# A decoder layer on eight cores: self-attention scores as 32-row products, row sums on VectorE, and a new order of fills

**Trace summary.** The page is one execution under the profiler, slowest core; times in us unless marked ns, Lnnn a source line. Parts: engine busy times, 40 slices in busy tenths (PEclk is TensorE's granted clock), DMA queues, the critical chain, the costliest instruction groups (busy, mean ns, idle before and its releaser), DMA issues.

```text
span 257.2 us, 6391 instructions; the slowest of 8 cores (252.3 to 257.2 us)
## 1 busy us (share of the span) xinstructions
PE 226.3 (88%) x2567; PEld 173.5 (67%) x2567; DVE 174.3 (68%) x314; ACT 150.9 (59%) x369; POOL 129.8 (50%) x133
## 2 busy tenths in 40 slices
PE   7497799999999799898898966898879698999994
PEld 3385347555585566575565645797769598999994
DVE  2748489585452656868786887676635894999633
ACT  2767897994462166787967877569533460943000
POOL 5098806603162023565655554446699208218682
PEclk9889799999999999999999999599999799999999
DMA  6999663302997992019917990000577068670001
GB/s 145 312 276 357 237 232 118 115 0 53 122 334 107 121 262 108 3 33 121 300 50 105 190 363 11 3 0 3 97 212 313 9 117 317 223 293 0 3 0 64
DMA packets 11752, 36.83 MB, mean 143 GB/s; under 512 B 5506, under 2 KB 6274, under 8 KB 8778
## 3 DMA queue, kind: packets, MB, share of 16 engines
q1 hardware_dynamic: 11724, 36.44, 52.8%
HBM read 30.96 MB, written 0.42 MB: 122 GB/s over the span
## 4 chain that ended last, share of the span: by engine, by line
PE 59%; ACT 11%; DVE 10%; DMA 9%; issue 4%; SPq 3%; POOL 2%; ACTq 0%; DVEq 0%; POOLq 0%
PE psum L1215 45%; DMA raw<-ctx 7%; PE psum L1414 3%; DVE negm L1072 3%; PE psum L1421 3%; ACT P_hi L822 2%; DMA QS<-qx_hi 2%; ACT P L823 2%; PE psum L1464 2%; PE psum L1261 2%; POOL P_lo L595 2%; ACT ew_hi L642 2%; PE psum L1438 2%; DVE ew_lo L856 1%; ACT probs L718 1%
## 5 line engine op out<-in xcount | busy, mean ns | idle before, releaser
L595 POOL TENSOR_TENSOR P_lo<-P,P_hi 128x400 f16<-128x400 f32 (+1 forms) x48 | 45.7, 953 | 52.1 <-ACT P L823 51.8
L1215 PE MATMUL psum<-nT_lo,ew_hi 128*128 128x100 f16 (+1 forms) x368 | 69.0, 228 | 1.0 <-issue 1.0
L1215 PE MATMUL psum<-nT_hi,ew_hi 128*128 128x100 f16 (+1 forms) x368 | 68.9, 228 | 0.5 <-DVE gateT L1007 0.5
L1215 PE MATMUL psum<-nT_hi,ew_lo 128*128 128x100 f16 (+1 forms) x368 | 68.9, 228 | 0.0
L856 DVE SCALAR_TENSOR_TENSOR ew_lo<-raw,ew_hi 128x512 f16<-128x512 f32 x64 | 49.3, 809 | 9.5 <-ACT ew_hi L642 9.4
L642 ACT ACTIVATE ew_hi<-raw 128x512 f16<-128x512 f32 x64 | 37.5, 628 | 17.1 <-DMA raw<-expert_w 11.6
L609 POOL TENSOR_TENSOR acc<-acc,tmp 128x800 f32<-128x800 f32 (+1 forms) x15 | 25.0, 1665 | 26.4 <-DVE tmp L969 24.7
L1215 PEld LDWEIGHTS psum<-nT_hi,ew_lo 128*128 128x128 f16 x368 | 37.0, 101 | 1.1 <-issue 1.1
L1215 PEld LDWEIGHTS psum<-nT_hi,ew_hi 128*128 128x128 f16 x368 | 37.1, 101 | 0.7 <-DVE gateT L1007 0.6
L1215 PEld LDWEIGHTS psum<-nT_lo,ew_hi 128*128 128x128 f16 x368 | 37.0, 100 | 0.1
L1072 DVE TENSOR_REDUCE negm<-psum 100x1 f32<-100x722 f32 x32 | 29.0, 906 | 9.5 <-PE psum L1414 9.2
(11 more groups left out here) (157 smaller groups left out, 506.2 us busy)
## 6 DMA issues: line engine op xcount, KB each, us to landing
raw<-expert_w SPq DMA_DIRECT2D x16, 1024.0 KB, 13.0
raw<-xqkv_w SPq DMA_DIRECT2D x3, 1024.0 KB, 9.7
raw<-ctx SPq DMA_DIRECT2D x4, 722.0 KB, 9.0
KS<-k_hi SPq DMA_DIRECT2D x8, 361.0 KB, 6.8
raw<-qkv_w SPq DMA_DIRECT2D x2, 1024.0 KB, 12.0
KS<-k_lo SPq DMA_DIRECT2D x4, 361.0 KB, 9.9
raw<-qkv_w SPq DMA_DIRECT2D x2, 512.0 KB, 7.1
raw<-out_w SPq DMA_DIRECT2D x1, 1024.0 KB, 6.2
```

Source lines behind the costliest of these rows:

```text
L595: pool.tensor_tensor(P_lo[r][0:m, 0:HB * T], P32[r][0:m, :], P_hi[r][0:m, 0:HB * T], ALU.subtract).then_inc(p_los, 1)
L1215: mm = pe.matmul(dst, a, b, start=(n == 0), stop=(n == 3 * KD - 1), skip_group_check=parts > 1)
```

**Timings so far.**

- time, median of 3 runs: 259.9 us (259.16 to 265.87)
- the profiled execution's own time: 258.97 us
- its span on the slowest core (core 6): 257.2 us
- spans of the eight cores: 252.3 to 257.2 us
- moved by DMA, 12.9 to 32.2 us (three of the page's 40 slices): 276, 357, 237 GB/s
- PE busy: 226.3 us (88%)
- VectorE (DVE) busy: 174.3 us (68%)
- ScalarE (ACT) busy: 150.9 us (59%)
- GpSimd (POOL) busy: 129.8 us (50%)
- granted TensorE clock, mean, core 6: 0.967

**Computes.**

```python
q, k, v = (qkv[0], qkv[1], qkv[2])        # x: 16 x 100 x 512, 16 heads of 32
logits = jnp.einsum('bhqd,bhkd->bhqk', q, k) / SCALE
dist = jnp.abs(pos[None, :] - pos[:, None])
alpha = jax.nn.softplus(decay_alpha)
logits = logits - alpha[:, None, None] * dist[None]
attn = jax.nn.softmax(logits, axis=-1)
out = jnp.einsum('bhqk,bhkd->bhqd', attn, v)
...
x = x + _L0_attn_ref(_layernorm(x, axis=-1), ...)
x = x + _L0_xattn_ref(_layernorm(x, axis=-1), ctx_1024, ...)   # keys and values from 722 context rows
x = x + _L0_ffn_ref(_layernorm(x, axis=-1), ...)               # 16 experts of 512 x 512, top 6
```

**Change tried.** The keys are stored without zeros (`kT`), and each head's scores are a product of their own over 32 rows, the four heads of a block in four row strips and four banks. ScalarE evacuates all keys. The exponentials give no sums any more; VectorE sums the probabilities by a reduction. A part's exponentials are divided into two runs of four heads, with an evacuation between them. The maxima are separate steps, behind the low halves of the key weights. Both value products follow the first scores. The fills are one unit each nearly throughout, and one more unit is made before cross-attention. GpSimd writes the decay in 4 instructions where it had 16. Of the bias rows only those of the values are loaded early.

```diff
 DEALT = [
-    ("M0", 2, [("K", 4, 0), ("K", 4, 1)]),
-    ("M4", 1, [("K", 5, 0)]),
-    ((0, 0), 2, [("K", 5, 1), ("V", 1, 0), ("K", 6, 0), ("K", 6, 1), ("K", 7, 0), ("K", 7, 1)]),
-    ((2, 0), 3, [("V", 1, 1), ("V", 1, 2), ("V", 1, 3), ("V", 1, 4), ("V", 1, 5)]), ((4, 3), KD, [("X", 0)]),
+    ("M0", 2, [("K", 4, 1), ("K", 5, 0)]),
+    ("M4", 1, [("K", 5, 1)]),
+    ((0, 0), 2, [("V", 1, 0), ("K", 6, 0), ("K", 6, 1), ("K", 7, 0), ("K", 7, 1)]),
+    ((1, 4), 3, [("V", 1, 1), ("V", 1, 2), ("V", 1, 3), ("V", 1, 4), ("V", 1, 5)]), ((4, 3), KD, [("X", 0)]),
     (TURN_AT, 1, [("T", 0)]), (ROUTE_AT, 1, [("R", 0)]), ((6, 1), 2, [("E", 0), ("E", 1), ("E", 2)]),
     ((7, 1), 1, [("G", 0), ("I", 0)]), ((7, 3), 2, [("E", 3)]),
 ]
 
 FILL_AT = {}
 for _point, _units in (
-        ("F1", [("K", 0, 0), ("K", 0, 1)]), ("F2", [("K", 1, 0)]), ("F3", [("K", 1, 1)]), ("F4", [("V", 0, 0)]),
-        ("F5", [("V", 0, 1)]), ("F6", [("V", 0, 2)]), ("F7", [("V", 0, 3)]), ("F8", [("V", 0, 4), ("K", 2, 0)]),
-        ("F9", [("K", 2, 1)]), ("F10", [("K", 3, 0), ("K", 3, 1), ("V", 0, 5)])):
+        ("F1", [("K", 0, 0)]), ("F2", [("K", 0, 1)]), ("F3", [("K", 1, 0)]), ("F4", [("K", 1, 1)]), ("F5", [("V", 0, 0)]),
+        ("F6", [("V", 0, 1)]), ("F7", [("V", 0, 2)]), ("F8", [("V", 0, 3)]), ("F9", [("V", 0, 4)]),
+        ("F10", [("K", 2, 0), ("K", 2, 1)]), ("F11", [("K", 3, 0)]), ("F12", [("K", 3, 1), ("V", 0, 5), ("K", 4, 0)])):
     FILL_AT[_point] = [(unit, 0, 1) for unit in _units]
...
-        kbd = at("kbd", [P, KD, LB, HB, T], F32)
-        qT = at("qT", [P, KD, NTK], F32)
-        probs = ring("probs", LB, [T, KD, HB * T], F32)
-        pT = ring("pT", LB, [T, KD, HB * T], F32)
-        decay_bias = at("decay_bias", [T, KD, HB * T], F32)
+        qT, kT = at("qT", [P, KD, NTK], F32), at("kT", [P, KD, NTK], F32)
+        probs = ring("probs", LB, [T, HB, KD * T], F32)
+        pT = ring("pT", LB, [T, HB, KD * T], F32)
+        decay_bias = at("decay_bias", [T, HB, KD * T], F32)
...
-        def score_bank(m, f2):
-
-            return (4, 6, 2, 4)[m] + f2
-
-        def turn_bank(m, f2):
-
-            return (6, 2, 4, 6)[m] + f2
-
-        ATTEND_BANK, OUT_BANK, LN2_BANK, Q_BANKS, WARM_UP_BANK = 2, 4, 6, (2, 3, 4, 5), 7
+        VALUE_BANK, SCORE_BANK = 2, 4
+
+        def turn_bank(m, j2):
+
+            return (2, 4, 6, 4)[m] + j2
+
+        ATTEND_BANK, OUT_BANK, LN2_BANK, Q_BANKS, WARM_UP_BANK = 2, 6, 4, (2, 3, 4, 5), 7
...
             load(2)
-            sp.dma_start(rows[:], row_bias).then_inc(rows_ld, 16)
+            sp.dma_start(vb_row, row_bias[:, 0:D]).then_inc(vb_ld, 16)
+            for piece in range(3, PIECE["xqkv", 2] + 1):
+                load(piece)
+            sp.dma_start(rows[:, D:], row_bias[:, D:]).then_inc(rows_ld, 16)
             sp.dma_start(router_raw[:], router_w).then_inc(router_ld, 16)
-            for piece in range(3, PIECE["ctx1", 1] + 1):
+            for piece in range(PIECE["wo", 0], PIECE["ctx1", 1] + 1):
...
-            for h in range(H):
-                pool.tensor_scalar(decay_bias[:, h // HB, (h % HB) * T:(h % HB + 1) * T], neg_dist[:],
-                                   softplus[:, 0, h:h + 1], None, ALU.mult).then_inc(decay_set, 1)
+            rates = softplus[:, 0, :].rearrange("q (f j) -> q j f", j=HB)
+            for j in range(HB):
+                pool.tensor_tensor(decay_bias[:, j, :].rearrange("q (f k) -> q f k", f=KD),
+                                   neg_dist[:].unsqueeze(1).to_broadcast([T, KD, T]),
+                                   rates[:, j, :].unsqueeze(2).to_broadcast([T, KD, T]), ALU.mult).then_inc(decay_set, 1)
...
             def qk_out(i):
                 act.wait_ge(qk_mm, i + 1)
                 src = psum[:, 4 + i % 4, 0:NTK]
-                if i < KD:
-                    act.activation(qT[:, i, :], src, ACT.Identity, bias=qkb_col[:, i:i + 1],
-                                   scale=1.0 / WS).then_inc(qk_ev, 1)
-                    return
-                for j in range(HB // 2):
-                    r = slice(HD * j, HD * j + HD)
-                    last = act.activation(kbd[r, i - KD, :, j, :], src[r, :].rearrange("p (b t) -> p b t", b=LB),
-                                          ACT.Identity, bias=qkb_col[r, i:i + 1], scale=1.0 / WS)
-                last.then_inc(k_ev, 1)
+                act.activation(qT[:, i, :], src, ACT.Identity, bias=qkb_col[:, i:i + 1],
+                               scale=1.0 / WS).then_inc(qk_ev, 1)
 
             act.wait_ge(qkb_ld, 16)
             qk_out(0)
@@ -701,28 +696,35 @@
             split_piece("qkv", 2)
             qk_out(2)
             qk_out(3)
-            act.wait_ge(kbd_set, 1)
-            qk_out(4)
-            qk_out(5)
             split_piece("ctx0", 0)
-            qk_out(6)
-            qk_out(7)
-            split_piece("ctx0", 1)
-
-            def exponentials(m):
+
+            def keys_out(i):
+                act.wait_ge(qk_mm, i + 1)
+                act.activation(kT[:, i - KD, :], psum[:, 4 + i % 4, 0:NTK], ACT.Identity, bias=qkb_col[:, i:i + 1],
+                               scale=1.0 / WS).then_inc(k_ev, 1)
+
+            keys_out(KD)
+            keys_out(KD + 1)
+            split(chunks_of(PIECE["ctx0", 1])[0])
+            keys_out(KD + 2)
+            keys_out(KD + 3)
+            split(chunks_of(PIECE["ctx0", 1])[1])
+
+            def exponentials(m, part):
 
                 b, hf = m // 2, m % 2
-                act.wait_ge(s1_max, m + 1)
-                for h in range(hf * H // 2, (hf + 1) * H // 2):
-                    pr = probs[b][:, h // HB, (h % HB) * T:(h % HB + 1) * T]
-                    last = act.activation(pr, pr, ACT.Exp, bias=sm_max[b][:, h:h + 1], accum_out=sm_sum[b][:, h:h + 1])
+                pr = probs[b][:].rearrange("q j (f k) -> q (j f) k", f=KD)
+                if part == 0:
+                    act.wait_ge(s1_max, m + 1)
+                for h in range(hf * H // 2 + part * H // 4, hf * H // 2 + (part + 1) * H // 4):
+                    last = act.activation(pr[:, h, :], pr[:, h, :], ACT.Exp, bias=sm_max[b][:, h:h + 1])
                 last.then_inc(s1_exp, 1)
...
             split_piece("xqkv", 1)
-            exponentials(0)
-            exponentials(1)
+            exponentials(0, 0)
+            evacuate("F1")
+            exponentials(0, 1)
+            exponentials(1, 0)
+            evacuate("F2")
             split_piece("xqkv", 2)
-            evacuate("F1")
+            exponentials(1, 1)
+            evacuate("F3")
             turned_probs(0)
-            exponentials(2)
-            evacuate("F2")
+            evacuate("F4")
+            exponentials(2, 0)
             turned_probs(1)
-            exponentials(3)
-            evacuate("F3")
+            exponentials(2, 1)
+            evacuate("F5")
             attended_hi(0)
-            evacuate("F4")
+            exponentials(3, 0)
+            evacuate("F6")
...
-                                         in1=decay_bias[:, f, :], op0=ALU.mult, op1=ALU.add).then_inc(s1_t, 1)
+                dve.wait_ge(s1_mm, b + 1)
+                j, bk = slice(2 * hf, 2 * hf + 2), SCORE_BANK + 2 * hf
+                dve.scalar_tensor_tensor(out=probs[b][:, j, :], in0=psum[0:T, bk:bk + 2, 0:KD * T], scalar=SCALE,
+                                         in1=decay_bias[:, j, :], op0=ALU.mult, op1=ALU.add).then_inc(s1_t, 1)
+
+            def largest(m):
+                b, hf = m // 2, m % 2
                 dve.wait_ge(s1_t, m + 1)
                 dve.tensor_reduce(sm_max[b][:, half(hf)], by_head(b)[:, half(hf), :], AX.X, ALU.max,
                                   negate=True).then_inc(s1_max, 1)
 
             def invert_sums(m):
                 b, hf = m // 2, m % 2
-                dve.wait_ge(s1_exp, m + 1)
+                dve.wait_ge(s1_exp, 2 * m + 2)
+                dve.tensor_reduce(sm_sum[b][:, half(hf)], by_head(b)[:, half(hf), :], AX.X, ALU.add).then_inc(s1_sum, 1)
+                dve.wait_ge(s1_sum, m + 1)
                 dve.reciprocal(sm_sum[b][:, half(hf)], sm_sum[b][:, half(hf)]).then_inc(s1_rec, 1)
...
-            keys_out(4)
-            keys_out(5)
-            keys_out(6)
-            keys_out(7)
-            v_out(0)
-            dve.wait_ge(decay_set, H)
+            dve.wait_ge(decay_set, HB)
             logits(0)
             logits(1)
+            split_piece("xqkv", 1)
+            largest(0)
+            largest(1)
+            dve.wait_ge(vb_ld, 16)
+            v_out(0)
+            evacuate("F1")
             v_out(1)
-            split_piece("xqkv", 1)
             invert_sums(0)
+            evacuate("F2")
             logits(2)
+            invert_sums(1)
             logits(3)
-            invert_sums(1)
-            evacuate("F1")
+            evacuate("F3")
+            largest(2)
             split_piece("xqkv", 2)
+            evacuate("F4")
+            largest(3)
+            evacuate("F5")
             invert_sums(2)
```

(125 more changed lines are left out.)

16 lines of the change are left out of this document (6 added, 10 removed).

**Predicted.** The changed stage was taken as a chain over all engines, later work as bound by TensorE. A first fill some 4 us sooner, less about 2 us for waiting transposes, left 2.1 us: 257.8 us, range 254.8 to 261.0.

**After the run.** The kernel now needs 5.0% more time.

The changed kernel takes 271.06 us (median of 4 runs, 270.8 to 273.63), beside 262.57 us for the kernel before in the same comparison (4 runs, 259.16 to 265.87). Some executions on this chip are some per cent longer whatever the kernel, with the cores of one die at a lower clock; without them the ratio is 1.0496, with a 95% interval of 1.0414 to 1.0577: slower. The profiled execution has a span of 271.8 us on its slowest core (260.2 to 271.8 over the eight), where the kernel before had 257.2 us.

What follows compares the result with a forecast made beforehand.

Steps and rivals of the forecast that it cites:

- TensorE saves 5.4 us of scores: Self-attention scores, ahead of the first fill: 7.4 us of TensorE against a mostly zero operand become about 2, 5.4 less.
- the four row strips run together: Self-attention scores: the 32 small products on four row strips run together, as the attention output's 64 passes did in 1.8 us.
- The keys come 1.3 us sooner: Front of the changed stage: 400 KB of bias rows move behind the context load, so keys come some 1.3 us sooner.
- The first fill starts 4 us sooner: First filling product, before at 38.08 us: 5.4 less on TensorE, 1.3 sooner, 2.6 off for the moved values product.
- The sums cost VectorE 3.9 us: Softmax, between exponentials and transposes: four added sums over 100x800 on VectorE, priced as the 986 ns maxima, 3.9 us.
- I take back about 2 us for transposes that wait: Self-attention transposes: they wait for exponentials, now split by fills, and for sums; about 2 us off the gain.
- The gain comes through, as the later work is bound by TensorE: Work after the changed stage: bound by TensorE, so it keeps the remaining 2.1 us of gain.
- The strongest way to the other side, four turns of over 2 us and 264 us: Transposes wait over 2 us for softmax at four turns: 8 us against 4 gained, near 264 us; slower by over 2%, 0.09.

**Why the prediction was wrong.**

I forecast 257.8 us from the 259.9 us then measured, no measurable change, and the kernel takes 271.06 us against 262.57 us: 5% slower.

**The main cause is the new order of the lists, not the new products.** F5 is the first of the fills that makes values of cross-attention. VectorE makes the low halves of its weights behind sums, decay, an evacuation and maxima that themselves wait for exponentials behind a split on ScalarE. On the slowest core TensorE reaches F5 2.2 us before these low halves are there, and would have reached it some 4 us before but for the 1.8 us that the transposes ahead of it waited. TensorE does 0.89 us of work between 44 and 48 us, and its clock falls to 0.50. With the new products kept, but the fills, the lists of all engines and the sums as in the kernel before, the median span of a core was 255.9 us (255.6 for the kernel before, 264.4 for the changed kernel). With only key units put into F5 and F6 the time from the last score product to cross-attention fell from 59.3 to 55.6 us, and with the exponentials ahead of the split as well to 52.2 us, where the kernel before has 48.1. So some two thirds of that stage's loss are shown by the edit that takes them away; for the rest the cause stays open in its parts.

- *TensorE saves 5.4 us of scores.* Right on the slowest core, 7.4 us became 1.9, but partly by luck: the 7.4 held a stretch at half clock. On the seven other cores 5.75 us became 1.9, a saving of 3.8 us. That the four row strips run together was right. The 16 products of a sequence took 0.96 us. In the kernel before 4 products of four times the columns took 2.85 us, which as an estimate is the time of these 16 one behind another, 3.0 times 0.96. The Trainium skill, "TensorE: Matmul & The Clock Gate", "Part 3: Packing small matmuls — row/col tiling", states a measured speedup of 3.07 times for four row tiles of 512 columns; the trace agrees.
- *The keys come 1.3 us sooner.* Too small: the first score product started at 25.1 where it was 28.4 (medians over cores). On the slowest cores the context landed at 21.83 instead of 24.24 us.
- *The first fill starts 4 us sooner.* 34.31 against 38.08 us on the slowest cores, so the number is right, but its terms are not: the keys gave more and the scores less than I had summed, and on this core of the changed kernel the two value products had half clock and took 7.0 us, where seven cores had 5.4. By medians over cores the first fill started 5.0 us sooner, at 32.3 instead of 37.2.
- *The sums cost VectorE 3.9 us.* Right in size (984 ns each), wrong in weight: with the sums back on ScalarE's accumulators the time from the last score product to cross-attention was 58.8 us, where it was 59.1.
- *I take back about 2 us for transposes that wait.* This is the step that failed. The transposes alone waited 4.35 us (0.84, 1.82, 0.50 and 1.19), F5 2.19 us more, and the half clock doubled F5's 2.6 us. I had priced the softmax chain and left out that a fill can wait too: which engine makes the operands of each fill, and when. In the kernel before the value weights' low halves ended at 46.99 us and the first values fill started at 48.19, a margin of 1.2 us. In the changed kernel they ended at 48.27. With TensorE some 4 us sooner that margin had to be used up.
- *The gain comes through, as the later work is bound by TensorE.* Wrong in sign. One more key unit stands ahead of the queries (1.85 us), and cross-attention, with one unit less to do while it waits for maxima, took 86.8 us where it took 83.7. Its waits for maxima grew from 6.1 to 8.6 us on core 0, and its time at half clock from 6.8 to 10.2 us (medians over cores). With that unit moved back into cross-attention it took 86.9 us, no less, and with keys in F5 and F6, and the unit still moved ahead, 84.8 us, with 5.1 us at half clock. So the moved unit does not by itself make this loss, and its cause was not settled.
- *The strongest way to the other side, four turns of over 2 us and 264 us.* The right place and the right direction, and too small: only one turn waited near 2 us, and neither F5 nor the clock was in it. At a chance of 0.09 it was far too cheap.

The parts of the loss up to cross-attention, on the slowest core: waits of TensorE 6.8 us where there were 0.9, some 2.7 us for F5 at half clock, 1.85 us for the added unit. That makes 10.5 of the 11.0 us between the medians.

**What to carry to other kernels.**

When work is taken off the front of TensorE's list, list for each product behind it when its operands are ready in the old trace: the smallest margin (here 1.2 us) is all that can be gained before another engine has to come sooner as well. Fill the place with units whose operands are old. Where the trace shows the clock falling behind idle time of TensorE, price that too: here the wait of 2.2 us cost F5 another 2.7. A filler that stands in a wait saves nothing when it is moved out of it: with one key unit less to do during the wait for the queries' DMA, that wait grew from 1.5 to 3.4 us. And read a price from more than the slowest core: it can hold a stretch at half clock that the others do not have, as the 7.4 us of the scores did.

**What the runs showed of the hardware.**

- A third granted clock, between the two levels. On two of the chips every execution of the changed kernel and of five of its variants (26 in all) had 2 to 6 cores, always in pairs, at 0.81 from about 28 to 189 us; their median spans were 271 to 277 us, those of the other cores 259 to 267 us. In its first four executions the changed kernel had none (their chip is not on record), nor had its variant with one values product ahead of the scores, in four on a third chip. Of the kernel before, one of 22 executions had one pair (clock 0.87 and 0.86 in the mean, 275.43 us); a second had a pair at 0.93 and 0.92, of which no trace was kept. The new products in the old order had none in four, on one of the chips where the new order always had it. The Trainium skill, "TensorE: Matmul & The Clock Gate", in "Seeing it yourself", tells of a peak-current limiter that takes a whole die to 13/16 of the clock. The ratio agrees (0.8125); the extent does not, since single pairs had it here while the other cores of the die ran at 1.00. The onset lies behind the first scores, in the values products. What in the new order brings it on was not settled.
- VectorE and GpSimd hold each other up on SBUF. With one order of the lists four low halves took 2.42 us on VectorE and GpSimd's addition 4.16 us; with the split placed sooner the halves took 4.64 us and the addition 1.71 us. In the kernel before the halves took 4.06 us beside an addition of 1.72.
